# Reordering the opening of a one-core token tower: Act products of block 1 before the recurrent products of block 0

## What was changed

- The TensorE list of the opening becomes: Act(0), Act(1), recurrent(0), recurrent(1), value(0), Act(2), recurrent(2), value(1), ffn(0); from block 3 on it is as before.
- Normalization, splits and transposes of block 1's input move ahead of the recurrent weights on ScalarE and VectorE; the bound of the recurrent weights moves into block 1's Act products.
- The sum of the two recurrent taps moves from GpSimd to VectorE.
- Block 1's z gets a second place in SBUF, in a tile that later holds the high half of the ffn weight. ScalarE's write of that weight therefore waits for kv_lo of block 1.
- The loads of the steps and of the value weight wait for an earlier semaphore; blocks 1 and 2 get a few reordered vector and scalar steps.

```diff
-        wffn = [sb(f"wffn_{n}", [P, KT, DIM], F16) for n in ("hi", "lo")]
+        spare = sb("spare", [P, PAIRS * 2 * BLOCK])
+        wffn = [spare[:, 0:KT * DIM // 2].bitcast(F16).rearrange("p (k c) -> p k c", k=KT),
+                sb("wffn_lo", [P, KT, DIM], F16)]
...
+        z_other = spare[:, :].rearrange("p (r c t) -> p r c t", r=PAIRS, c=2)
+        def z_of(i):
+            return z_other if i == 1 else z_main
...
-            sp.wait_ge(s_flo[D1], NSEQ)
+            sp.wait_ge(s_flo[D3], NSEQ)
...
             gather(1)
-            for k in range(KT):
-                pool.wait_ge(s_wrec[k], 16)
-            pool.wait_ge(s_flo[D1], NSEQ)
-            pool.tensor_tensor(by_k(rec_sum), ...)
             inverse_std(1)
...
             def act_shared(i):
                 for p in range(PAIRS):
-                    pe.wait_ge(s_rsig, 4 * (i - 1) + 2 * p + 2)
+                    if i == 1:
+                        pe.wait_ge(s_z, 3 + p)
+                    else:
+                        pe.wait_ge(s_rsig, 4 * (i - 1) + 2 * p + 2)
...
             def act_rest(i, p):
                 act_term(i, p, D3, 1).then_inc(s_aps, 1)
-                if i == 2 and p == 1:
-                    pe.wait_ge(s_t, 1)
-                    bound(FFN_W)
+                if i == 1 and p == 0:
+                    bound(REC_W)
                 act_term(i, p, D1, 0).then_inc(s_aps, 1)
...
             first_act_term(D3, 1, 4, 3, s_aps_odd)
-            bound(REC_W)
             first_act_term(D1, 0, 5, 4, s_aps_even)
-            for i in range(NBLK):
-                if i > 0:
-                    act_shared(i)
-                    act_rest(i, 0)
-                if i > 0:
-                    act_rest(i, 1)
+            act_shared(1)
+            act_rest(1, 0)
+            act_rest(1, 1)
+            rec_product(0)
+            bound(VAL_W)
+            rec_product(1)
+            pe.wait_ge(s_kvlo, 2)
+            for t in range(TT):
+                val_product(0, t)
+            for i in range(2, NBLK):
+                act_shared(i)
+                act_rest(i, 0)
+                act_rest(i, 1)
+                if i == 2:
+                    rec_product(i)
                 if i == 2:
                     pe.wait_ge(s_sc[FFN_W], 4)
...
-                rec_product(i)
-                if i == 0:
-                    bound(VAL_W)
+                if i > 2:
+                    rec_product(i)
...
 # ScalarE, opening
+            norm_even(1)
+            norm_odd(1)
+            x_hi(1, E)
+            act.wait_ge(s_wlo[ACT_W], 4)
+            for n in (0, 2, 1, 3):
+                z_sigmoid(0, n)
+            x_hi(1, D3)
+            act_copy(1, 0)
+            x_hi(1, D1)
+            act_copy(1, 1)
+            z_square(0)
             act.wait_ge(s_sc[REC_W], 4)
             act.wait_ge(s_wsum[1], 1)
             weight_hi(REC_W, wrec[0][:, E, :, :], by_k(rec_sum))
...
 # VectorE, opening
             for s in range(NSEQ):
                 first_lo(D3, s)
+            norm_stats(1)
             weight_lo(ACT_W, 3, ...)
             for s in range(NSEQ):
                 first_lo(D1, s)
-            for k in range(KT):
-                rec_chunk(k)
+            norm_bias(1)
+            weight_lo(ACT_W, 4, ...)
+            x_lo(1, E)
+            rec_chunk(0)
+            odd_difference(1)
+            even_difference(1)
+            rec_chunk(1)
+            x_lo(1, D3)
+            rec_chunk(2)
+            x_lo(1, D1)
+            rec_chunk(3)
             largest(amax[:, REC_W:REC_W + 1], chunk_max[:, 1, :], s_amax[REC_W])
+            dve.tensor_tensor(by_k(rec_sum), ...)
             weight_scale(REC_W)
```

More of the change, by code:

```diff
@@ L88, in tower_kernel @@
         chain = sb("chain", [P, 3, PAIRS, 2, BLOCK])
-        z, ab, cd = [chain[:, n, :, :, :] for n in range(3)]
+        z_main, ab, cd = [chain[:, n, :, :, :] for n in range(3)]
+        z_other = spare[:, :].rearrange("p (r c t) -> p r c t", r=PAIRS, c=2)
+        def z_of(i):
+            return z_other if i == 1 else z_main
         kv = [sb(f"kv_{n}", [P, PAIRS, 2, BLOCK], F16) for n in ("hi", "lo")]
@@ L324, in _ @@
                     gather(2)
+                    inverse_std(2)
                     pool.wait_ge(s_wlo[VAL_W], 1)
@@ L335, in _ @@
                     plain_std(i - 1)
-                if has(i + 2):
+                if i > 0 and has(i + 2):
                     inverse_std(i + 2)
@@ L441, in rec_product @@
                 for s in range(NSEQ):
-                    pe.wait_ge(s_z, 4 * i + 2 * s + 2)
+                    if i == 0:
+                        pe.wait_ge(s_z, 4 + 2 * s + 2)
+                    elif i == 1:
+                        pe.wait_ge(s_rsig, 2 * s + 2)
+                    else:
+                        pe.wait_ge(s_z, 4 * i + 2 * s + 2)
                     rec_term(i, s, E, 0, 1).then_inc(s_rshare, 1)
+                if i == 2:
+                    pe.wait_ge(s_t, 1)
+                    bound(FFN_W)
                 for s in range(NSEQ):
@@ L553, in norm_even @@
             def norm_even(j):
+                if 0 < j < 3:
+                    act.wait_ge(s_nb, j + 1)
                 if j == 1:
@@ L597, in z_sigmoid @@
                 p, e = n // 2, 1 - n % 2
-                if i > 0 and n == 0:
+                if i == 2 and n == 0:
+                    act.wait_ge(s_kvlo, 2)
+                if i > 2 and n == 0:
                     act.wait_ge(s_kvlo, 2 * i)
@@ L649, in z_square @@
                 act.wait_ge(s_zc, 2 * i + 2)
-                act.activation(ab, z, ACT.Square).then_inc(s_sq, 1)
+                act.activation(ab, z_of(i), ACT.Square).then_inc(s_sq, 1)
             def logarithms(i):
                 act.preload_act_table_set("natural_log_exp_and_others")
-                act.activation(cd, z, ACT.Ln).then_inc(s_lnz, 1)
+                act.activation(cd, z_of(i), ACT.Ln).then_inc(s_lnz, 1)
                 act.wait_ge(s_sum, i + 1)
@@ L674, in sines @@
                 act.wait_ge(s_ang, i + 1)
-                act.activation(z[:, :, 1, :], z[:, :, 1, :], ACT.Sin).then_inc(s_sin, 2)
+                act.activation(z_of(i)[:, :, 1, :], z_of(i)[:, :, 1, :], ACT.Sin).then_inc(s_sin, 2)
                 act.wait_ge(s_abs, 2 * i + 2)
-                act.activation(z[:, :, 0, :], cd[:, :, 1, :], ACT.Sin, bias=half_pi[:, :], scale=-1.0)\
+                act.activation(z_of(i)[:, :, 0, :], cd[:, :, 1, :], ACT.Sin, bias=half_pi[:, :], scale=-1.0)\
                     .then_inc(s_sin, 2)
@@ L687, in pair_sines @@
                     act.wait_ge(s_ang, i + 1)
[L688 removed]
+                    act.activation(z_of(i)[:, p, 1, :], z_of(i)[:, p, 1, :], ACT.Sin).then_inc(s_sin, 1)
                     act.wait_ge(s_abs, 2 * i + p + 1)
[L690 removed]
+                    act.activation(z_of(i)[:, p, 0, :], cd[:, p, 1, :], ACT.Sin, bias=half_pi[:, :], scale=-1.0)\
                         .then_inc(s_sin, 1)
@@ L736, in _ @@
             weight_hi(REC_W, wrec[0][:, E, :, :], by_k(rec_sum))
[L737 to L740, removed]
+            z_sigmoid(1, 0)
+            z_sigmoid(1, 1)
             weight_hi(REC_W, wrec[0][:, D3, :, :], two_tap(rec_nat)[:, :, 1, :])
-            z_sigmoid(0, 3)
+            z_sigmoid(1, 2)
+            z_sigmoid(1, 3)
             weight_hi(REC_W, wrec[0][:, D1, :, :], two_tap(rec_nat)[:, :, 0, :])
             rec_copy(0, 0)
-            z_square(0)
-            norm_odd(1)
+            logarithms(0)
             rec_copy(0, 1)
-            norm_even(1)
-            x_hi(1, E)
-            logarithms(0)
             act.preload_act_table_set("sigmoid_and_others")
[L752 to L757, removed]
             tangent(0)
             arctangent(0)
-            act_copy(1, 0)
+            for n in range(TT):
+                rec_sigmoid(0, n)
             act.preload_act_table_set("natural_log_exp_and_others")
             modulus_exp(0)
-            act_copy(1, 1)
             act.wait_ge(s_sc[VAL_W], 4)
             weight_hi(VAL_W, wval[0][:, :, :], by_k(val_nat))
+            rec_copy(1, 0)
             pair_sines(0)
@@ L769, in _ @@
                 pair_kv_hi(0, r)
-            for n in range(TT):
-                z_sigmoid(1, n)
+            rec_copy(1, 1)
+            norm_even(2)
+            norm_odd(2)
+            x_hi(2, E)
             z_square(1)
             logarithms(1)
[L774 to L778, removed]
             squares(0)
-            rec_copy(1, 1)
             x_hi(2, D3)
             x_hi(2, D1)
+            modulus_exp(1)
             act.preload_act_table_set("sigmoid_and_others")
+            rec_sigmoid(1, 0)
+            rec_sigmoid(1, 1)
             tangent(1)
             arctangent(1)
-            for n in range(TT):
-                rec_sigmoid(1, n)
+            rec_sigmoid(1, 2)
+            rec_sigmoid(1, 3)
             act_copy(2, 0)
@@ L790, in _ @@
             sines(1)
+            for n in range(TT):
+                z_sigmoid(2, n)
```

(66 more changed lines are left out.)

28 lines of the change are left out of this document (7 added, 21 removed).

## The program it belongs to

```python
h  = table[ids]
x  = layernorm(h)
ct = concat([shift_by_one_token(x), x])            # two taps
z  = sigmoid(relu(ct @ W_act.T))                   # "Act" products; pairs (re, im)
m  = cummax(sqrt(re*re + im*im), axis=time)
kv = cumulative complex product of (re/m, im/m) over time
r  = sigmoid(relu(ct @ W_rec.T))                   # "recurrent" products
h  = h + (kv @ W_val.T) * r**4                     # "value" products
xq = ternary(layernorm(h), 0.33, 0.5)
h  = h + xq @ (ternary(W_ffn, 0.2, 0.6) + variation).T   # "ffn" products
```

## Baseline

| what | us |
|---|---|
| median of three runs | 821.09 (820.12 to 821.56) |
| profiled execution | 818.47 |
| its span | 816.7 |
| TensorE busy | 787.4 (96%) |
| VectorE busy | 710.3 (87%) |
| ScalarE busy | 577.0 (71%) |
| GpSimd busy | 145.7 (18%) |

### Its profile

How to read it: one execution, slowest core, us unless ns; L and a number is a source line. 1 busy time by engine, 2 the same in 40 slices (tenths; PEclk the granted TensorE clock), 3 DMA queues, 4 the chain that set the end, 5 groups by cost and what they waited for, 6 DMA issues and landing times.

```text
span 816.7 us, 12377 instructions
## 1 busy us (share of the span) xinstructions
PE 787.4 (96%) x4762; PEld 468.0 (57%) x4762; DVE 710.3 (87%) x1152; ACT 577.0 (71%) x585; POOL 145.7 (18%) x114
## 2 busy tenths in 40 slices
PE   3888999999999999999999999999999999999998
PEld 2746474564747557474664747456474655747443
DVE  7998998989889898988888898888898888885897
ACT  4698968786768778586776858678676767856660
POOL 6306103003021312030031302112130121000001
PEclk9999999999999999999999999999999999999999
DMA  7337421627291909153280824619174360902023
GB/s 271 98 65 219 90 40 52 129 75 159 74 159 34 199 1 209 24 143 90 81 152 0 197 37 117 116 40 178 17 152 81 97 136 2 181 1 78 1 78 128
DMA packets 145597, 81.65 MB, mean 100 GB/s; under 512 B 131986, under 2 KB 132114, under 8 KB 145539
## 3 DMA queue, kind: packets, MB, share of 16 engines
q1 hardware_dynamic: 138786, 59.89, 35.0%
q0 software_dynamic: 5664, 18.88, 8.7%
q10 hardware_dynamic: 1088, 2.10, 0.7%
HBM read 24.28 MB, written 16.78 MB: 50 GB/s over the span
## 4 chain that ended last, share of the span: by engine, by line
PE 86%; DVE 6%; ACT 4%; DMA 1%; issue 1%; POOL 0%; SPq 0%; ACTq 0%; DVEq 0%
PE bank L433 27%; PE bank L356 27%; PE bank L460 18%; PE bank L474 14%; DVE chain L901 1%; DMA h<-table,rows 1%; ACT chain L650 1%; DVE chunk_max L907 1%; DVE chain L1062 1%; DMA xs<-xo 1%; DVE kv_lo L1077 1%; ACT wrec_hi L536 0%; ACT chain L604 0%; DVE stats L1107 0%; DVE stats L945 0%
## 5 line engine op out<-in xcount | busy, mean ns | idle before, releaser
L278 POOL DMA_INDIRECT h<-table,rows x64 | 94.4, 1474 | 148.4 <-DMA out<-h 132.6
L356 PE MATMUL bank<-xT_hi,wact_hi 128*128 128x256 f16 x768 | 115.5, 276 | 2.8 <-ACT r L700 2.1
L356 PE MATMUL bank<-xT_lo,wact_hi 128*128 128x256 f16 x768 | 114.0, 273 | 0.0
L356 PE MATMUL bank<-xT_hi,wact_lo 128*128 128x256 f16 x768 | 113.8, 273 | 0.0
L460 PE MATMUL bank<-wval_hi,kv_hi 128*128 128x512 f16 x256 | 97.9, 382 | 5.7 <-DVE kv_lo L1077 5.7
L433 PE MATMUL bank<-wrec_hi,xT_hi 128*128 128x512 f16 x384 | 98.6, 380 | 2.1 <-ACT bank L593 1.8
L433 PE MATMUL bank<-wrec_lo,xT_hi 128*128 128x512 f16 x384 | 98.6, 380 | 0.1
L433 PE MATMUL bank<-wrec_hi,xT_lo 128*128 128x512 f16 x384 | 98.6, 380 | 0.0
L460 PE MATMUL bank<-wval_lo,kv_hi 128*128 128x512 f16 x256 | 97.7, 382 | 0.0
L460 PE MATMUL bank<-wval_hi,kv_lo 128*128 128x512 f16 x256 | 97.7, 382 | 0.0
L474 PE MATMUL bank<-wffn_lo,q 128*128 128x512 f16 x256 | 97.2, 380 | 0.0
(11 more groups left out here) (132 smaller groups left out, 1355.4 us busy)
## 6 DMA issues: line engine op xcount, KB each, us to landing
out<-h SPq DMA_DIRECT2D x15, 1024.0 KB, 5.3
xs<-xo SPq DMA_DIRECT2D x15, 448.0 KB, 3.6
chain<-w_act SPq DMA_DIRECT2D x4, 512.0 KB, 5.1
h<-w_rec ACTq DMA_DIRECT2D x4, 512.0 KB, 6.4
h<-table,rows POOLq DMA_INDIRECT x64, 5.3
q<-w_val SPq DMA_DIRECT2D x1, 1024.0 KB, 5.6
h<-w_ffn POOLq DMA_DIRECT2D x1, 1024.0 KB, 5.9
q<-w_var POOLq DMA_DIRECT2D x1, 1024.0 KB, 5.9
```

The source lines that it names most:

```text
L278: pool.indirect_dma_start(h[:, j % SLOTS, t, :], None, table, bass.IndirectOffsetOnAxis(ap=rows[:, TT * j + t:TT * j + t + 1], axis=0),).t ...
L356: ins = pe.matmul(dst.rearrange("p (s t) -> p s t", s=NSEQ), wact[a][:, kind, k, c * P:(c + 1) * P], xT[i % 2][b][:, kind, :, k, :], start ...
```

## On the chip

The edit cost 1.8% of the run time.

The change made the kernel slower: 834.69 us (833.27 to 835.99, four runs) against 820.61 us (819.72 to 821.56, four runs). The ratio is 1.0176, with a 95% interval of 1.0162 to 1.0191. The profiled execution's span is 831.5 us against 816.7.

A forecast was written before the change was run, and what follows sets the result against it. TensorE was taken to bound the kernel. Of 11.7 us at stake in the opening, about 6.5 us would return as new waits and clock loss, leaving 5 us: 816 us from 821, between 811.5 and 821.

The forecast's parts named there:

- TensorE bounds the kernel and the loss or gain lies in the opening: Whole kernel: TensorE hardly waits past the first 140 us, so only the opening's 11.7 us are at stake.
- the wait for the recurrent weight: Opening: TensorE's wait for the largest recurrent weight, 2.4 us, which the change removes.
- both waits for kv_lo: Ahead of the value products in the opening: two TensorE waits, 5.7 us together, that should go.
- block 1's inputs: Block 1's Act products, now straight behind block 0's: 4 to 6 us of new waits, in place of 2.1 us.
- the wait for kv_lo would be won with the step that hides it: Recurrent products of blocks 0 and 1 go ahead of block 0's value products: kv_lo waits and clock loss go, 7.2 us.
- The way to the slower side: Opening: late VectorE inputs and feed-forward weights bring 14 us of new waits, time 823 us; chance of slower 0.16.
- VectorE was named as the limit: Opening: VectorE, busy 17.92 and 16.65 of 20 us, limits the gain and gets one more addition of 2048 columns.

## Looking back

### Why the prediction was wrong

**The main cause.** The forecast was 816 us, 5 us less than the kernel before; the kernel took 834.7 us, 14.1 us more. Starting block 1's Act products early and making the recurrent weights later put the phase chains (the steps that make z into kv) far behind. The low half of block 0's kv, kv_lo, which the value products need, ended at 91.1 us instead of 77.2, and that of block 1 at 142.8 instead of 122.6. The delay begins with VectorE's clamp of block 0's z, the chain's first step: it ran at 52.0 us instead of 41.7, because in VectorE's list it stood behind block 1's shifted input and behind the largest values, the sum and the scale of the recurrent weight. Of the 11.4 us for which the clamp was ready, VectorE worked 10.15 us on those steps and waited 1.13 us for the weight's bound, which TensorE made at about 51 us instead of 33. ScalarE waited 6.15 us for the clamp, and from 40 to 60 us it worked 10.5 us where it had worked 19.9.

Three runs show that this lateness is the loss. With block 0's value products put back ahead of block 1's recurrent ones, the kernel took 834.7 us, the same as with the whole change: those products started 13.15 us later than in the kernel before, and the recurrent and Act products behind them took 15.54 and 15.72 us, as such products take there. With both chains moved ahead in the lists of ScalarE and VectorE as well, they started 5.8 us earlier and the kernel took 827.8 us; kv_lo of block 0 ended at 82.2 us there, and the low half of the value weight, made right behind it, was the last thing they waited for. With the chain of block 0 moved ahead only up to its sines, and then held by the statistics of block 2's rows, they started 3.4 us later and the kernel took 837.2 us. In these three kernels, the fastest first, block 2's Act products started 7.8, 14.0 and 17.4 us later than the 104.80 us of the kernel before, and the kernels took 7.6, 14.7 and 17.3 us longer than it.

**Point by point.**

- That TensorE bounds the kernel and the loss or gain lies in the opening: right. From 200 to 780 us, 580 us, it is busy 579.2 us in the kernel before and 580.0 in the kernel after.
- That the wait for the recurrent weight (2.4 us) and both waits for kv_lo (5.7 us) would go: right, neither is in the waits after.
- That block 1's inputs would cost 4 to 6 us of new waits: right in size. They cost 1.3 and 2.0 us for their transposes, and 2.5 us in block 0's Act products, for a weight half that VectorE made only after the statistics of block 1's rows: 5.8 us. Behind that last wait 16 products took 3.32 us against 1.91, at a granted clock of 0.56, so 1.4 us of clock as well.
- That the wait for kv_lo would be won with the step that hides it, 5.7 us of waits and 1.5 us of clock: this is the step that failed. The sum took the kv_lo waits as gone because block 1's recurrent products now lay in front of them, and let the end of kv_lo stay where it was, at 77.2 us. It moved to 91.1 us. Recurrent products lasting 15.5 us hid it, and then TensorE stood 9.7 us ahead of block 2's Act products, lost about 2 us of clock there, and waited 4.7 us for bank copies inside the recurrent products. In the kernel before those recurrent products lay between the value products and block 2's Act products and covered the gates (the value products times r**4), the residual (the addition to h) and the recurrent sigmoids, which free the banks; in the changed order nothing does.
- The way to the slower side was named as late shifted inputs, ternary inputs and feed-forward weights on VectorE. The direction was there, and 4.7 us did come in at the ffn products, for gates that were late. But its largest piece, the recurrent sigmoids behind block 1's chain, was not seen, and neither was the idle time of ScalarE.
- VectorE was named as the limit, with the tap sum of the recurrent weight (2.28 us) as added work. The sum itself did not hold the clamp: it ended at 50.38 us, and VectorE still waited 1.13 us for the weight's bound behind it. It was the order of VectorE's list that cost, and not the amount of its work: in its new order it was idle 5.2 us from 40 to 60 us, and with both chains moved ahead the same work took 7.0 us less time than with the value products put back alone.

**The wait at block 2 is where the lateness shows, more than its source.** Moving two of the sigmoids ahead of block 1's exponential, and two right behind it, gave 5.6 us back (829.1 us), so in the changed order that much of the loss hangs on ScalarE's list alone. But it did not add up. Moving block 0's gates ahead as well, with all four sigmoids ahead, took the wait for sigmoids down to 0.7 us, but 6.7 us came back as a wait for a bank copy and the time was 834.4 us. Three kernels whose TensorE waits mostly for sigmoids, for a copy, or for kv_lo took 835.1, 834.4 and 834.7 us. Whether all four sigmoids ahead, without the gates, would win more than 5.6 us was not tried.

### What to carry to other kernels

A wait that ends with another engine's long chain is won only if that chain still ends when it did. So put down, for each list that the change edits, when the chain's first and last step will run, and not only which wait disappears. Where steps are put ahead in an in-order list, everything behind them comes later, also what has nothing to do with them: block 1's input and a weight's scale that now comes 18 us later took with them a clamp whose input had been ready for 11 us, and only 1.13 us of these were a wait. And when a wait is removed and another of its size comes in further down, look upstream for idle time on the helper engines.

### What was not expected of the hardware

- The same wait did not always cost clock. Behind the wait of 3.33 us for the second bank copy, the first four recurrent products took 1.04 us in the kernel after and 1.84 us in the kernel with the sigmoids moved, at the same place in TensorE's list. The granted clock in the 3 us from there was 1.00 in the one and 0.52 in the other. What decides between them, no run here shows.
- A table switch cost only its load. With the sigmoids moved, the load ran from 110.59 us for 1.28 us and the exponential started at 111.88 us. The Trainium skill, on the page "ScalarE: Activation LUTs", section "What ACT_TABLE_LOAD costs", gives 1283 ns for the load, which the trace meets, and some 1380 ns more for a drain with every switch; here no such gap stands between sigmoid, load and exponential, and the measurement decides.
